# Shared FFN stage of a one-core gated block: residual loads and result stores in halves of 512 columns, and another place for two VectorE splits

**Profiler page.** The page is one execution under the profiler, slowest core; times in us unless marked ns, Lnnn a source line. Parts: engine busy times, 40 slices in busy tenths (PEclk is TensorE's granted clock), DMA queues, the critical chain, the costliest instruction groups (busy, mean ns, idle before and its releaser), DMA issues.

```text
span 4555.4 us, 71624 instructions
## 1 busy us (share of the span) xinstructions
PE 4385.9 (96%) x27338; PEld 4059.9 (89%) x27338; DVE 2749.4 (60%) x2975; ACT 1463.4 (32%) x1939; POOL 877.1 (19%) x1072
## 2 busy tenths in 40 slices
PE   7999999999999999999699999999999999999997
PEld 7999999999999999999577777777789888888986
DVE  7999999999999999998443442122233233233232
ACT  4454555545454554543211111111112121121120
POOL 1222222121222222121000004442001111121111
PEclk9999999999999999999799999999999999999999
DMA  3333333333333333332623223333343334344332
GB/s 105 112 115 109 117 106 111 106 111 115 111 115 106 112 108 111 111 111 79 130 70 97 85 82 98 88 100 68 109 127 90 91 96 112 77 105 109 75 92 47
DMA packets 208689, 457.65 MB, mean 100 GB/s; under 512 B 39696, under 2 KB 105722, under 8 KB 208566
## 3 DMA queue, kind: packets, MB, share of 16 engines
q1 hardware_dynamic: 181718, 388.45, 29.8%
q0 software_dynamic: 26848, 67.41, 7.2%
HBM read 285.86 MB, written 169.89 MB: 100 GB/s over the span
## 4 chain that ended last, share of the span: by engine, by line
PE 45%; DMA 5%; DVE 1%; issue 1%; SPq 0%; ACT 0%; POOL 0%; DVEq 0%; POOLq 0%
PE moe_ps L1440 10%; PE moe_ps L1441 10%; PE moe_ps L1442 10%; PE moe_ps L1458 4%; PE moe_ps L1460 4%; PE moe_ps L1459 4%; DMA moe_y<-out 2%; DMA out<-moe_y 2%; PE moe_psT L1429 1%; DMA out<-moe_y,moe_add_i 1%; DVE moe_zl L1338 0%; DVE moe_y L1365 0%; DMA moe_zin<-zT_d 0%; DMA moe_raw<-in_L_ffn_shared_w 0%; SPq L896 0%
## 5 line engine op out<-in xcount | busy, mean ns | idle before, releaser
L569 PE MATMUL att_psY<-att_kv_hi,att_tz_hi 128*128 128x288 f32 x4608 | 1393.6, 302 | 31.3 <-DVE att_kv_lo L445 31.3
L570 PE MATMUL att_psY<-att_kv_lo,att_tz_hi 128*128 128x288 f32 x4608 | 1359.5, 295 | 0.0
L571 PE MATMUL att_psY<-att_kv_hi,att_tz_lo 128*128 128x288 f32 x4608 | 1355.9, 294 | 0.0
L569 PEld LDWEIGHTS att_psY<-att_kv_hi,att_tz_hi 128*128 128x128 f32 x4608 | 865.4, 188 | 31.2 <-issue 31.2
L1440 PE MATMUL moe_ps<-moe_zh,moe_w1h 128*128 128x512 f32 (+2 forms) x2368 | 860.5, 363 | 33.6 <-DVE moe_zl L1338 21.8
L571 PEld LDWEIGHTS att_psY<-att_kv_hi,att_tz_lo 128*128 128x128 f32 x4608 | 867.8, 188 | 0.0
L570 PEld LDWEIGHTS att_psY<-att_kv_lo,att_tz_hi 128*128 128x128 f32 x4608 | 867.7, 188 | 0.0
L1441 PE MATMUL moe_ps<-moe_zl,moe_w1h 128*128 128x512 f32 (+2 forms) x2368 | 858.9, 363 | 0.0
L1442 PE MATMUL moe_ps<-moe_zh,moe_w1l 128*128 128x512 f32 (+2 forms) x2368 | 856.6, 362 | 0.0
L1351 DVE TENSOR_TENSOR moe_hid<-moe_ps,moe_act_s 128x512 f32<-128x512 f32 (+2 forms) x148 | 91.7, 619 | 897.4 <-PE moe_ps L1442 874.6
L344 ACT ACTIVATE att_y<-att_psY 128x576 f32<-128x576 f32 x512 | 333.6, 652 | 862.8 <-PE att_psY L571 861.0
(11 more groups left out here) (163 smaller groups left out, 5446.5 us busy)
## 6 DMA issues: line engine op xcount, KB each, us to landing
att_kT<-in_cT SPq DMA_DIRECT2D x64, 512.0 KB, 4.3
att_xn<-in_x SPq DMA_DIRECT2D x64, 512.0 KB, 5.8
att_tz_hi<-filt_hi SPq DMA_DIRECT2D x64, 512.0 KB, 3.9
att_tz_lo<-filt_lo SPq DMA_DIRECT2D x64, 512.0 KB, 4.7
out<-att_x SPq DMA_DIRECT2D x64, 512.0 KB, 4.0
z_d<-att_z SPq DMA_DIRECT2D x64, 512.0 KB, 3.7
zT_d<-att_zT SPq DMA_DIRECT2D x64, 512.0 KB, 5.0
moe_zin<-zT_d SPq DMA_DIRECT2D x64, 512.0 KB
```

Of the source, the lines that this page charges most:

```text
L569: nc.tensor.matmul(acc, tz_hi[u][:, d:d + P], hi, start=(c == 0), stop=False)
L570: nc.tensor.matmul(acc, tz_hi[u][:, d:d + P], lo, start=False, stop=False)
L571: last = nc.tensor.matmul(acc, tz_lo[u][:, d:d + P], hi, start=False, stop=(c == a))
```

**Timings so far.**

| | before |
|---|---|
| measured time, median | 4553.86 us |
| the profiled execution: its time, its span | 4557.24 us, 4555.4 us |
| PE busy | 4385.9 us (96%) |
| DVE busy | 2749.4 us (60%) |
| ACT busy | 1463.4 us (32%) |
| POOL busy | 877.1 us (19%) |
| DMA, share of 16 engines (hardware queue) | 29.8% |

**Task.**

```python
def _ffn(x, w1, w2):
    h = x @ w1                       # 1024 -> 1024
    x1, x2 = jnp.split(h, 2, axis=-1)
    return x1 * jax.nn.silu(x2) @ w2 # 512 -> 1024

x = x + jnp.tanh(g_xattn[0]) * _L0_xattn_ref(...)          # written to out, z = layernorm(x)
flat_x = x.reshape(T, D)                                   # of z, T = 8192, D = 1024
shared_sum = jax.vmap(_ffn, in_axes=(None, 0, 0))(flat_x, shared_w1, shared_w2).sum(0)
...
routed_sum = jnp.zeros_like(flat_x).at[sel_idx].add(out * w[:, :, None])
return x + jnp.tanh(g_ffn[0]) * (shared_sum + routed_sum)
```

**Modification.** Residual loads and result stores of the shared expert are made per half of 512 columns, with semaphores of their own for each buffer and half. An eviction waits for its own half of the residual; a residual half is loaded once the same half of the buffer has been stored. SyncE's order of issues within a window is given by two functions, `first_rows` and `last_rows`. In the window, `turn_at` puts the low-part splits of the next group's tiles (in shared groups) before the halves 0, 0, 3 and 4 instead of 0, 2, 4 and 6, so that VectorE does two splits ahead of its first eviction. At the end of the stage the loads of the first routed expert's last two weight pairs stand behind the first half of that group's rows. The bytes moved are the same.

```diff
--- before.py
+++ after.py
@@ -663,7 +663,7 @@
     assert slots == PER * M and M <= P and HALF <= BANK and H % (2 * GT) == 0 and GT * P <= BANK
     assert PER % 2 == 0 and E % 2 == 1 and E >= 5 and E * H <= BANK
 
-    o_rows = out[0:T, :].rearrange("(b h j) l -> h b j l", b=B, j=HD)
+    o_half = [out[0:T, b * HALF:(b + 1) * HALF].rearrange("(b h j) l -> h b j l", b=B, j=HD) for b in range(2)]
     list_of = [list_d, nc.dram_tensor("list_e", (E * slots + P, 2), I32).ap()]
 
     def rows_of(n):
@@ -776,8 +776,8 @@
         hh_set, hl_set = m.sem("hh_set"), m.sem("hl_set")
         down = m.sem("down")
         y_set = m.sem("y_set")
-        res_in = [m.sem(f"res_in{t}") for t in range(2)]
-        stored = [m.sem(f"stored{t}") for t in range(2)]
+        res_in = [[m.sem(f"res_in{t}_{b}") for b in range(2)] for t in range(2)]
+        stored = [[m.sem(f"stored{t}_{b}") for b in range(2)] for t in range(2)]
         list_made = m.sem("list_made")
         list_init = m.sem("list_init")
         staged = m.sem("staged")
@@ -857,13 +857,19 @@
                 return GT // 2 * grp.k + t // 2
             return PER // 2 * (grp.n - 1) + (grp.at + t) // 2
 
+        def turn_at(grp, t, halves):
+
+            if halves == 0:
+                return 0
+            return (0, 0, 3, 4)[t] if grp.kind == "shared" else t * halves // grp.nt
+
         def window(prev, nxt):
 
             halves = [("half", t, b) for t in range(prev.nt) for b in range(2)] if prev else []
             tiles = nxt.nt if nxt else 0
             order = []
             for a in range(max(len(halves), 1)):
-                order += [("tile", t, None) for t in range(tiles) if t * max(len(halves), 1) // tiles == a]
+                order += [("tile", t, None) for t in range(tiles) if turn_at(nxt, t, len(halves)) == a]
                 order += halves[a:a + 1]
             return order
 
@@ -895,13 +901,41 @@
                 wait(sp, zl_set, GT * k + (t - 1))
                 sp.dma_start(zin[t % 2][:, :], zT_d[GT * k + t].rearrange("p c n -> p (c n)")).then_inc(z_in[t % 2], 16)
 
-            def residual(k, t):
-                wait(sp, stored[t % 2], 16 * (GT // 2 * k + t // 2))
-                sp.dma_start(y[t % 2][:, :], o_rows[GT * k + t]).then_inc(res_in[t % 2], 16)
-
-            def store(k, t):
-                sp.wait_ge(y_set, 2 * (GT * k + t) + 2)
-                sp.dma_start(o_rows[GT * k + t], y[t % 2][:, :]).then_inc(stored[t % 2], 16)
+            def half_of(t, half):
+                return y[t % 2][:, half * HALF:(half + 1) * HALF]
+
+            def residual(k, t, half):
+                wait(sp, stored[t % 2][half], 16 * (GT // 2 * k + t // 2))
+                sp.dma_start(half_of(t, half), o_half[half][GT * k + t]).then_inc(res_in[t % 2][half], 16)
+
+            def store(k, t, half):
+                sp.wait_ge(y_set, 2 * (GT * k + t) + (half + 1))
+                sp.dma_start(o_half[half][GT * k + t], half_of(t, half)).then_inc(stored[t % 2][half], 16)
+
+            def first_rows(k):
+
+                store(k, 0, 0)
+                store(k, 0, 1)
+                residual(k, 2, 0)
+                store(k, 1, 0)
+                residual(k, 2, 1)
+                store(k, 1, 1)
+                residual(k, 3, 0)
+                residual(k, 3, 1)
+
+            def last_rows(k, ahead):
+
+                store(k, 2, 0)
+                store(k, 2, 1)
+                if ahead:
+                    residual(k + 1, 0, 0)
+                store(k, 3, 0)
+                if ahead:
+                    residual(k + 1, 0, 1)
+                store(k, 3, 1)
+                if ahead:
+                    residual(k + 1, 1, 0)
+                    residual(k + 1, 1, 1)
 
             load_z(0, 0)
             load_pair(0, 0, shared_w1[0])
@@ -920,8 +954,9 @@
                 sp.dma_start(rows_of(n), lists[0][:, :, :].bitcast(I32)).then_inc(list_init, 16)
             load_w2(0, shared_w2[0])
             sp.wait_ge(rdone, SCORE_STEPS)
-            residual(0, 0)
-            residual(0, 1)
+            for t in range(2):
+                for half in range(2):
+                    residual(0, t, half)
             load_z(1, 2)
             load_z(1, 3)
             load_z(2, 0)
@@ -931,16 +966,10 @@
 
                 load_z(k + 1, 2)
                 load_z(k + 1, 3)
-                store(k - 1, 0)
-                residual(k - 1, 2)
-                store(k - 1, 1)
-                residual(k - 1, 3)
+                first_rows(k - 1)
                 load_z(k + 2, 0)
                 load_z(k + 2, 1)
-                store(k - 1, 2)
-                residual(k, 0)
-                store(k - 1, 3)
-                residual(k, 1)
+                last_rows(k - 1, True)
 
             with sp.Fori(1, LEAD) as k:
                 shared_rows(k)
@@ -951,26 +980,18 @@
                 shared_rows(k)
             load_z(GS - 1, 2)
             load_z(GS - 1, 3)
-            for t in range(4):
-                store(GS - 3, t)
-                if t < 2:
-                    residual(GS - 3, t + 2)
-                else:
-                    residual(GS - 2, t - 2)
-            for t in range(4):
-                store(GS - 2, t)
-                if t < 2:
-                    residual(GS - 2, t + 2)
-                    load_pair(1, t + 2, routed_w1[0])
-                else:
-                    residual(GS - 1, t - 2)
+            first_rows(GS - 3)
+            last_rows(GS - 3, True)
+            first_rows(GS - 2)
+            load_pair(1, 2, routed_w1[0])
+            load_pair(1, 3, routed_w1[0])
+            last_rows(GS - 2, True)
             load_w2(1, routed_w2[0])
-            for t in range(4):
-                store(GS - 1, t)
-                if t < 2:
-                    residual(GS - 1, t + 2)
+            first_rows(GS - 1)
+            last_rows(GS - 1, False)
             for t in range(2):
-                sp.wait_ge(stored[t], 16 * (GT // 2 * GS))
+                for half in range(2):
+                    sp.wait_ge(stored[t][half], 16 * (GT // 2 * GS))
                 sp.sem_inc(y_free[t], 1)
             with sp.Fori(2, E + 1) as n:
                 for j in range(FC):
@@ -1075,7 +1096,8 @@
             rows(None, one[0], one[1])
             rows(None, one[1], one[2])
             for t in range(2):
-                pool.wait_ge(stored[t], 16 * (GT // 2 * GS))
+                for half in range(2):
+                    pool.wait_ge(stored[t][half], 16 * (GT // 2 * GS))
             two = expert_groups(2, 0)
             rows(one[0], one[2], two[0])
             rows(one[1], two[0], two[1])
@@ -1361,7 +1383,7 @@
                 dve.wait_ge(down, 2 * (grp.tile + t) + (half + 1))
                 cols = slice(half * HALF, (half + 1) * HALF)
                 if grp.kind == "shared":
-                    dve.wait_ge(res_in[s], 16 * round_at(grp, t) + 16)
+                    dve.wait_ge(res_in[s][half], 16 * round_at(grp, t) + 16)
                     nc.vector.scalar_tensor_tensor(out=y[s][:, cols], in0=ps2[:, half, 0:HALF], scalar=tg[:, 0:1],
                                                    in1=y[s][:, cols], op0=ALU.mult, op1=ALU.add).then_inc(y_set, 1)
                 else:
```

**Outcome.** Run time went down by 1.6%.

| | before | changed |
|---|---|---|
| measured time, median | 4553.82 us (4547.65 to 4558.1, 4 runs) | 4481.18 us (4475.59 to 4485.18, 4 runs) |
| ratio, 95% interval | | 0.9841 (0.9824 to 0.9858) |
| span of the profiled execution | 4555.4 us | 4479.3 us |
| PE busy | 4385.9 us | 4365.8 us |

The account below looks back on a forecast made before the run. The prediction took TensorE to bound the shared stage, stopping once per window for tile 2's residual; 96 us recoverable less 14 us of new wait and 15 us of remaining late waits gave 67 us, so 4487 us, range 4462 to 4520 us.

Parts of the forecast that it names:

- The chain and its direction: Shared stage: TensorE waits for evictions needing tile 2's residual, loadable only after tile 0's store; 62.8 us idle; faster, chance 0.94.
- What could come back, put at 96 us: Shared stage: at most some 96 us can return, from 62.8 us of idle and about 33 us of low clock.
- that part was put at 33 us: Low granted clock after the waits: at least 27 us in 16 windows, about 33 as longer waits should cost more.
- The start of the store, 1.5 us sooner: Tile 0's store, no longer waiting for its second eviction or SyncE's issue behind a late split, starts 1.5 us sooner.
- A half transfer saves 1 us: Residual loads and stores in the shared stage: half the bytes per transfer, estimated to save 1 us apiece.
- The new wait behind two splits, 14 us: VectorE's second split precedes its first eviction, so each window's third half waits about 0.9 us, 14 us over 16 windows.
- The fear that it would bring the low clock, at 4515 us: Should even the new 0.9 us wait bring the low clock, some 27 us go again, giving about 4515 us.
- The waits left beside the list scatter, 15 us: Late windows, where transfers are slower: 2.5 us of wait left in each of about six, 15 us in all.
- The other side, no faster halves and 4595 us: Half transfers take as long as whole ones, twice as many queue on SyncE; old wait stays, some 4595 us; slower 0.03.

Follow-up runs that it names:

- changed, second trace: The changed kernel run again unaltered, on the same chip as the kernel with half transfers and stores ahead of the z load: 4481.0 us, ratio 0.9835.
- changed, with one split first: Against the changed kernel, the second VectorE split one place later (splits before halves 0, 1, 3 and 4): 4479.29 us, ratio 0.983.

**Why the prediction was nearly right, and which terms were off.**

**Main cause.** A window is the stretch in which TensorE does the second product of a group, four tiles of two halves, while VectorE evicts these halves and splits the next group's z tiles. In 14 of the 16 windows of the shared expert's stage TensorE stopped ahead of tile 3's second product, 62.8 us in all, because the evictions of tile 2 were late: they need a residual that can be loaded only after tile 0's result has been stored from the same buffer. The change shortened that chain at both ends, and most of the wait, with the low clock behind it, went. Three edits of the kernel before, each by itself, show it: with half transfers alone the kernel took 4494.1 us, with the splits alone moved 4512.1 us, and with nothing but two issues of SyncE swapped (the store ahead of the z load of tile 3) 4509.4 us, beside 4558.2 us before. The change with both parts has the ratio 0.9841. The gains don't add: 64 and 46 us alone, 73 us together, because each part takes from the same wait and what is beyond its end is slack.

The chain in one early window of each kernel, in us; the times are from the first split to the store's issue, from there to the residual's issue, and from there to the eviction's start:

| kernel | to issue | store | load | sum | TensorE's wait behind it |
|---|---|---|---|---|---|
| before | 5.30 | 5.12 | 5.73 | 16.15 | 3.6 |
| splits alone | 3.86 | 5.15 | 5.90 | 14.91 | 1.4 |
| halves alone | 5.30 | 4.44 | 4.07 | 13.81 | 1.2 |
| store ahead of z load alone | 3.47 | 4.32 | 5.72 | 13.51 | 0.9 |
| changed | 3.23 | 4.97 | 3.96 | 12.16 | none |
| halves, stores ahead of z load | 2.10 | 3.94 | 4.74 | 10.78 | none |

The wait is what the sum has over 12.6 us, or over 13.4 us where the two splits delay TensorE by 0.8 us first. The 12.6 us is read off these rows: the three kernels that wait with their splits in the old places give it alike.

What the waits cost over the whole stage can be worked out from the starts of the matmuls in the traces. A half is 12 matmuls, 2.72 us at full clock; what passes beyond that from the first start of one half to the first start of the next is lost. Some 0.9 us at the windows' starts is the same in all kernels. The rest, summed over the 14 windows, in us, beside what the profiled span lost or won:

| kernel | lost at tile 1's halves (behind the two splits) | lost from tile 3's halves on (the residual) | both, below the kernel before | span, below the kernel before |
|---|---|---|---|---|
| before | 0.1 | 91.6 | | |
| splits alone | 7.6 | 46.2 | 37.8 | 38.2 |
| halves alone | 0.0 | 34.9 | 56.7 | 58.9 |
| store ahead of z load alone | 0.0 | 43.4 | 48.2 | 49.1 |
| changed | 7.6 | 7.5 | 76.5 | 76.1 |
| changed, second trace | 7.9 | 6.6 | 77.1 | 75.2 |
| changed, with one split first | 0.1 | 12.7 | 78.9 | 78.6 |
| halves, stores ahead of z load | 0.0 | 3.4 | 88.1 | 89.0 |

The two last columns agree within 2.2 us, so nearly the whole difference lies in these two places. The last two windows, in which no tiles of the shared stage are split, take 24.4 and 23.6 us in every one of these kernels, so the weight loads that the change moved at the end of the stage play no part that shows.

**The chain and its direction: right.** The residual behind the store was named as what TensorE waits for, with 62.8 us of idle. With stores ahead of the z load and half transfers 2.1 us of it are left. Two details were read wrongly: the matmuls that stand still are those of tile 3 and not of tile 2, as six of the window's halves are done when TensorE stops, and the waits are 14 of 4.5 us on the mean, not 16 of 3.9 us.

**What could come back, put at 96 us: some 4 us too high.** By the starts of the matmuls 91.6 us were lost, 65.0 us in the halves that hold the waits and 26.5 us behind them, where the low clock is; that part was put at 33 us. The kernel with almost no wait left gained 86.5 us (4554.9 to 4468.4 us), and its profile has 27.5 us less PE busy time (4385.9 to 4358.4 us). Longer waits cost more, as assumed, but not all of them: the low clock took 1.7 us behind the 3.6 us wait of an early window and 2.6 us behind the longest, of 7.0 us, yet 1.8 and 1.5 us behind waits of 5.6 and 6.0 us. The granted clock was 0.72 over six microseconds behind the 3.6 us wait, and 0.52 behind that of 7.0 us (stretch, its length, PE busy, granted clock, DMA share, GB/s):

```profile
2912.00:2918.00 6.00, 5.56 (x14) 0.52 0.38 95
```

At the lower of the clock's two levels, 1.2 GHz, the starts lie 0.43 us apart, and at 2.4 GHz 0.227 us. The Trainium skill, "TensorE: Matmul & The Clock Gate", part 1 with its section "Wait — 56ns, not 53.3ns?", gives 426.7 ns from start to start for 512 columns at 1.2 GHz and 215.7 ns at 2.4 GHz. The trace of before agrees on the first, and is some 5% slower on the second.

**The start of the store, 1.5 us sooner: 2.1 us in the early windows, 2.6 us in late ones.** The reason was right and can be sharpened. It isn't where VectorE does the second split that counts, but that SyncE, which issues in order, stands at a z load that waits for that split. With old split places and the stores put ahead of that load the kernel took 4468.4 us, on the same chip as the changed one with 4481.0 us. The Trainium skill, "DMA: Bandwidth & Descriptors", section "Anatomy of one DMA — SWDGE (gpsimd) path", says that a semaphore wait happens on the issuing sequencer, ahead of dispatch, and the trace agrees: no store is issued while SyncE waits at the load ahead of it.

**A half transfer saves 1 us: right for the store by itself, too little for the load.** On the mean of the five early windows the kernel before has 5.0 us of store and 5.75 us of load. With halves alone it is 3.95 and 4.07 us, a saving of 1.1 and 1.7 us. In the changed kernel the load is as short, 4.04 us, but the store takes 4.9 us from its issue, hardly less than the whole one. There both z loads are issued within 1.8 us ahead of it; with one of them ahead even a whole store took 4.3 to 4.6 us, so the traffic ahead is the likely reason. By the fit in the section of the Trainium skill just named, 2.0 us and the bytes at 436 GB/s for a DMA that GpSimd issues, halving 512 KB would save an estimated 0.6 us. Here, on SyncE's queue, both savings of the halves-alone kernel are larger.

**The new wait behind two splits, 14 us: about twice too large.** It was put at 0.9 us in each of 16 windows. By the starts it costs 0.85 to 1.2 us in the first five windows, nothing in the sixth and about 0.4 us in each of the next eight, 7.6 us together. In the last two windows no split was moved. Of the 8.0 us that the records call idle, 3.2 us are this wait; the other 4.8 us, from 2713 us on, stand ahead of tile 3's halves. The fear that it would bring the low clock, at 4515 us, didn't come true: after 0.57 us of wait the granted clock was 1.00, and it was 1.00 over all these windows, 2304 to 3330 us.

**The waits left beside the list scatter, 15 us: twice too large too.** By the starts the old wait still costs 7.5 us in the changed kernel, in seven windows from 2713 to 3200 us (6.6 us in its second trace). In the six windows beside the scatter the load fell from 5.8 to 6.6 us to 3.9 to 4.1 us, by 2.1 us on the mean where 1 us had been put in; the store from 7.0 to 6.5 us on the mean, by less than that; and the store began 2.6 us sooner and not 1.5 us.

Together: 91.6 us to be had, less 7.6 us and less 7.5 us, leaves 76.5 us, and the span fell by 76.1 us (the profiled execution of before took 3 us more than the median). The forecast of 67 us came within 6 us of the measured 72.6 us partly by luck, since a pool that was 4 us too large was set against two remainders, 14 and 15 us, that were together 14 us too large.

**The other side, no faster halves and 4595 us:** didn't occur. The load did get faster by 1.7 us, and the eight more issues per window found SyncE with time to spare: in the changed kernel it issued nothing from 2340 to 2377 us.

What stays open: why the load gains more than the store from halving, and which of the low-clock stretches would have gone with a slightly shorter wait.

**To carry to other kernels.**

Follow a wait of the busiest engine back through every hand, the issuing engine's program order too: a DMA issue that is ready may stand behind one whose wait has nothing to do with it, and swapping the two gained 1.0% here with no byte and no instruction changed. When a buffer is stored and reloaded in place, its round trip is store plus load, and with halves alone both got shorter. Before an engine's work is reordered to bring a wait forward, ask whether the issue alone can be reordered: with half transfers, the kernel with the splits moved ahead took 12.6 us more than the one with the issues reordered.

**What the runs showed of the hardware.**

A short wait costs TensorE more than its idle time in the records (0.57 us idle, 0.8 us in starts of matmuls), as the recorded ends of matmuls overlap and the first matmul behind a wait takes 0.50 us.

The length of a wait alone does not say whether the low clock follows. In the kernel with only the store moved TensorE stood still for 3.53 us, and the granted clock stayed at 1.00 (the first matmul behind the wait, then the stretch: its length, PE busy, granted clock, DMA share, GB/s):

```profile
2808.54 0.50 PE L1458 MATMUL moe_ps<-moe_w2h,moe_hh 128*128 128x512 f32 x1 [3.53 <-DVE moe_y L1365]
2808.00:2814.00 6.00, 5.46 (x24) 1.00 0.27 74
```

With halves alone a wait of 2.03 us was followed by 0.72:

```profile
2733.59 0.51 PE L1480 MATMUL moe_ps<-moe_w2h,moe_hh 128*128 128x512 f32 x1 [2.03 <-DVE moe_y L1387]
2733.00:2739.00 6.00, 5.41 (x17) 0.72 0.43 126
```
